# Cross attention: the next batch's context split by halves of its columns, key and value groups moved by one or two steps

## The diff under test

The context of the next batch comes in eight parts instead of four pieces: part `k` holds two tiles (`k % 4`) by one half of the columns (376 for parts 0 to 3, 374 for parts 4 to 7), in six slots of the buffer that held three pieces. POOL makes the high half of parts 0 and 4 and the low halves of all eight; ACT makes the other six high halves; DVE makes none. The low columns are overwritten after keys(3, 0), the high columns after keys(3, 1). The last values group moves from before step 0 into step 0; keys(1, 0) moves from step 0 to the end of the batch before; keys(0, 0) of the next batch moves from step 7 to step 6, keys(0, 1) from the end to step 7. DVE's inverses of step 6 stand where those of the other steps do. The first batch's context is loaded and split as before.

```diff
-    EARLY = [("keys", 0, 0), ("keys", 0, 1), ("values", 0)]
-    order = [("values", t) for t in range(1, MT)]
+    EARLY = [("keys", 0, 0), ("keys", 0, 1), ("keys", 1, 0), ("values", 0)]
+    BETWEEN = [("values", MT - 1), ("keys", 1, 1), ("keys", 2, 0), ("keys", 2, 1), ("keys", 3, 0), ("keys", 3, 1),
+               ("keys", 0, 0), ("keys", 0, 1)]
+    order = [("values", t) for t in range(1, MT - 1)]
     for h in range(NH):
-        order += [("keys", h // 2 + 1, h % 2)] if h < NH - 2 else []
+        order += [BETWEEN[h]]
         order += [("product", h - 2)] if h >= 2 else []
-        order += [("keys", 0, 0)] if h == NH - 1 else []
         order += [("transposes", h - 1, n) for n in range(MT // 2)] if h >= 1 else []
-    order += [("keys", 0, 1), ("product", NH - 2)] + [("transposes", NH - 1, n) for n in range(MT // 2)]
+    order += [("keys", 1, 0), ("product", NH - 2)] + [("transposes", NH - 1, n) for n in range(MT // 2)]
     order += [("values", 0), ("product", NH - 1)]
...
-        raw = m.sb("raw", [128, 3, CHUNK, CTX_LEN])
+        raw = m.sb("raw", [128, 3, CHUNK * KW])
...
+        CONTEXT0 = 1
+        PARTS = 2 * NC
+        SLOTS_RAW = 6
+
+        def part(k):
+            s, n = k // NC, k % NC
+            cols = slice(0, HALF) if s == 0 else slice(HALF, CTX_LEN)
+            slot = k % SLOTS_RAW
+            source = raw[:, slot // 2, (slot % 2) * CHUNK * HALF:(slot % 2 + 1) * CHUNK * HALF]\
+                .rearrange("p (t s) -> p t s", t=CHUNK)[:, :, 0:cols.stop - cols.start]
+            rows = slice(n * CHUNK, (n + 1) * CHUNK)
+            return source, ctx_hi[:, rows, cols], ctx_lo[:, rows, cols], cols
...
             def load_context(b):
-                for n in range(NC):
-                    wait_buffer(context_round(b), n)
-                    sp.dma_start(piece(context_round(b), n)[0], ctxT[bass.ds(b, 1), :, n * CHUNK:(n + 1) * CHUNK, :]
-                                 .rearrange("o p t s -> p (o t) s")).then_inc(raw_loaded[n], 16)
+                for k in range(PARTS):
+                    source, _, _, cols = part(k)
+                    n = k % NC
+                    wait_slot(b, k)
+                    sp.dma_start(source, ctxT[bass.ds(b, 1), :, n * CHUNK:(n + 1) * CHUNK, cols]
+                                 .rearrange("o p t s -> p (o t) s")).then_inc(part_loaded[k], 16)
...
# POOL
             def body(b, more):
                 for h in range(NH):
+                    normalise(b, h)
+                    if more and h == NH - 4:
+                        pool.wait_ge(ring_full, number(b, "keys", 3, 0) + 1)
+                        part_split_hi(b + 1, 0)
+                        for k in range(NC):
+                            part_split_lo(b + 1, k)
                     if more and h == NH - 3:
-
                         pool.wait_ge(ring_full, number(b, "keys", 3, 1) + 1)
-                        split_hi(context_round(b + 1))
-                    normalise(b, h)
-                    if more and h == NH - 3:
-                        split_lo(context_round(b + 1))
+                        part_split_hi(b + 1, NC)
+                        for k in range(NC, 2 * NC - 2):
+                            part_split_lo(b + 1, k)
+                    if more and h == NH - 2:
+                        for k in range(2 * NC - 2, 2 * NC):
+                            part_split_lo(b + 1, k)
...
# ACT
                 for h in range(NH):
-                    if more and h == NH - 1:
-                        split_hi(context_round(b + 1), 3)
                     exponents(b, h)
-                    if h < NH - 2:
-                        keys(b, h // 2 + 1, h % 2)
+                    if more and h in (NH - 3, NH - 2):
+                        part_split_hi(b + 1, (h - NH + 3) * NC + 3)
+                    if BETWEEN[h][0] == "values":
+                        values(b, MT - 1)
+                    elif BETWEEN[h] not in EARLY:
+                        keys(b, *BETWEEN[h][1:])
+                    elif more:
+                        keys(b + 1, *BETWEEN[h][1:])
                     if h >= 2:
                         product(b, h - 2)
-                    if h == NH - 1 and more:
-                        keys(b + 1, 0, 0)
                     if h >= 1:
                         transposes(b, h - 1)
-
-                    if more and h in (NH - 3, NH - 2):
-                        split_hi(context_round(b + 1), h - NH + 4)
+                    if more and h in (NH - 4, NH - 3):
+                        for n in (1, 2):
+                            part_split_hi(b + 1, (h - NH + 4) * NC + n)
...
# DVE
                     maxima(b, h)
-                    if more and h == NH - 2:
-                        split_lo(context_round(b + 1), 1)
-                    if more and h == NH - 1:
-                        split_lo(context_round(b + 1), 2)
-                        split_lo(context_round(b + 1), 3)
-                    if h != NH - 2:
-                        inverses(b, h)
+                    inverses(b, h)
...
# PE, in keys: the next batch's low halves are waited for by both halves of pair 0
-                    if pair == 0 and n == 0 and c % CHUNK == 0:
+                    if pair == 0 and c % CHUNK == 0:
                         if isinstance(b, int) and b == 0:
-                            wait_split(pe, WK, c // CHUNK)
-                        wait_split(pe, context_round(b), c // CHUNK)
+                            if n == 0:
+                                wait_split(pe, WK, c // CHUNK)
+                                wait_split(pe, CONTEXT0, c // CHUNK)
+                        else:
+                            pe.wait_ge(part_lo, part_count(b, n * NC + c // CHUNK))
```

More of the change, by code:

```diff
@@ L630, in cross_attention @@
     BEFORE = JOBS - PLACE["keys", 0, 0]
+    LEFT = 1 + MT // 2
+    GAP = LEFT + 1
     FIRSTS = sum(job[0] != "keys" for job in order)
@@ L668, in cross_attention @@
         pool_hi, pool_lo = m.sem("pool_hi"), m.sem("pool_lo")
+        part_loaded = [m.sem(f"part_loaded{k}") for k in range(2 * NC)]
+        part_hi, first_hi, part_lo = m.sem("part_hi"), m.sem("first_hi"), m.sem("part_lo")
         key_first = m.sem("key_first")
@@ L716, in cross_attention, with part_count @@
         WK, WV = 0, 2
-        def context_round(b):
-            return 1 if isinstance(b, int) and b == 0 else b + 2
+        CONTEXT0 = 1
[9 more added lines that the diff above has]
+            return source, ctx_hi[:, rows, cols], ctx_lo[:, rows, cols], cols
+        def part_count(b, k):
+            return (b - 1) * PARTS + k + 1
         def piece(rnd, n):
-            buf = raw[:, n % 3]
+            width = FEAT if rnd in (WK, WV) else CTX_LEN
+            buf = raw[:, n % 3, 0:CHUNK * width].rearrange("p (t f) -> p t f", t=CHUNK)
             size = CHUNK * FEAT
@@ L729, in piece @@
                 buf = stage_v[:, 3 * size:3 * size + CHUNK * CTX_LEN].rearrange("p (t s) -> p t s", t=CHUNK)
-            part = slice(n * CHUNK, (n + 1) * CHUNK)
-            if isinstance(rnd, int) and rnd in (WK, WV):
+            rows = slice(n * CHUNK, (n + 1) * CHUNK)
+            if rnd in (WK, WV):
                 hi, lo = (wk_hi, wk_lo) if rnd == WK else (wv_hi, wv_lo)
-                return buf[:, :, 0:FEAT], hi[:, part, :], lo[:, part, :]
-            return buf, ctx_hi[:, part, 0:CTX_LEN], ctx_lo[:, part, 0:CTX_LEN]
+                return buf, hi[:, rows, :], lo[:, rows, :]
+            return buf, ctx_hi[:, rows, 0:CTX_LEN], ctx_lo[:, rows, 0:CTX_LEN]
         def loaded(rnd, n):
@@ L756, in wait_buffer, with wait_slot @@
             def wait_buffer(rnd, n):
[L758 to L761, removed]
+                if rnd == WV:
+                    wait_split(sp, *((rnd, 0) if n == 3 else (CONTEXT0, n)))
+            def wait_slot(b, k):
+                if k >= SLOTS_RAW:
+                    sp.wait_ge(part_lo, part_count(b, k - SLOTS_RAW))
+                elif isinstance(b, int) and b == 1:
+                    wait_split(sp, WV, (3, 1, 2)[k // 2])
                 else:
-                    wait_split(sp, rnd - 1, 3 if n == 0 and not (isinstance(rnd, int) and rnd == 2) else n)
+                    sp.wait_ge(part_lo, part_count(b - 1, k + SLOTS_RAW if k + SLOTS_RAW < PARTS else k))
             def load_weights(rnd, cols):
@@ L770, in load_weights, with load_context0 @@
                                  .rearrange("(t p) n -> p t n", p=128)).then_inc(loaded(rnd, n)[0], 16)
+            def load_context0():
+                for n in range(NC):
+                    sp.dma_start(piece(CONTEXT0, n)[0], ctxT[0, :, n * CHUNK:(n + 1) * CHUNK, :]).then_inc(raw_loaded[n], 16)
             def load_context(b):
-                for n in range(NC):
-                    wait_buffer(context_round(b), n)
-                    sp.dma_start(piece(context_round(b), n)[0], ctxT[bass.ds(b, 1), :, n * CHUNK:(n + 1) * CHUNK, :]
```

(100 more changed lines are left out.)

## The computation

```python
b, n, _ = t.shape                      # x: (8, 224, 512), context: (8, 750, 1024)
q = _split_heads(jnp.einsum('bnd,df->bnf', x, Wq))          # 16 heads of 64
kv = jnp.einsum('bmc,cf->bmf', context, Wkv)
k, v = jnp.split(kv, 2, axis=-1)
...
k = jnp.concatenate((nk, k), axis=-2)  # one null key and value more: 751 keys
v = jnp.concatenate((nv, v), axis=-2)
sim = jnp.einsum('bhid,bhjd->bhij', q * scale, k)
attn = jax.nn.softmax(sim, axis=-1)
out = jnp.einsum('bhij,bhjd->bhid', attn, v)
```

## The kernel as it stood

| what | us |
| --- | --- |
| three runs: median (lowest to highest) | 2699.83 (2694.93 to 2700.45) |
| the profiled execution: own time, and span of its records | 2691.08, 2689.5 |
| TensorE (PE) busy in the span | 2329.4 (87%) |
| VectorE (DVE) busy | 1472.1 (55%) |
| ScalarE (ACT) busy | 1055.0 (39%) |
| GpSimd (POOL) busy | 704.4 (26%) |
| cross attention, both halves | from about 320 to about 2023 |

### One profiled run, no edit

How to read it: one execution, slowest core, us unless ns; L and a number is a source line. 1 busy time by engine, 2 the same in 40 slices (tenths; PEclk the granted TensorE clock), 3 DMA queues, 4 the chain that set the end, 5 groups by cost and what they waited for, 6 DMA issues and landing times. The chain is left out here.

```text
span 2689.5 us, 40452 instructions
## 1 busy us (share of the span) xinstructions
PE 2329.4 (87%) x13671; PEld 2077.3 (77%) x13671; DVE 1472.1 (55%) x2802; ACT 1055.0 (39%) x1975; POOL 704.4 (26%) x749
## 2 busy tenths in 40 slices
PE   6999599999999999959999999999996947888870
PEld 5999588989988989848898898998995735666660
DVE  4444346547547547454564654754755865555545
ACT  2111124435435335333452443543533105665651
POOL 4666412212112113131221221211211313333330
PEclk9999799999999999969999999999998968998995
DMA  6777522021021121021201202102103425656327
GB/s 232 256 252 241 201 80 66 1 66 33 33 66 25 41 66 25 7 104 60 67 20 46 63 3 66 32 35 66 25 8 121 124 105 199 238 189 222 110 94 223
DMA packets 116579, 263.13 MB, mean 98 GB/s; under 512 B 15124, under 2 KB 56196, under 8 KB 114340
## 3 DMA queue, kind: packets, MB, share of 16 engines
q1 hardware_dynamic: 96052, 189.05, 22.0%
q0 software_dynamic: 20192, 72.89, 7.9%
q10 hardware_dynamic: 272, 0.39, 0.0%
HBM read 273.17 MB, written 70.91 MB: 128 GB/s over the span
## 5 line engine op out<-in xcount | busy, mean ns | idle before, releaser
L836 POOL TENSOR_SCALAR xa_probs<-xa_probs,xa_stat 112x752 f32<-112x752 f32 x256 | 227.9, 894 | 1207.3 <-DVE xa_stat L1022 1207.3
L89 PE MATMUL xa_ring<-xa_ctx_hi,xa_wk_hi 128*128 128x376 f32 x1024 | 349.9, 342 | 66.2 <-POOL xa_ctx_lo L824 49.0
L90 PE MATMUL xa_ring<-xa_ctx_lo,xa_wk_hi 128*128 128x376 f32 x1024 | 346.8, 339 | 0.0
L91 PE MATMUL xa_ring<-xa_ctx_hi,xa_wk_lo 128*128 128x376 f32 x1024 | 345.9, 338 | 0.0
L981 DVE TENSOR_TENSOR xa_v<-xa_ring,xa_v 128x512 fp32r<-128x512 f32 x96 | 66.4, 692 | 451.9 <-ACT xa_v L873 443.3
L89 PE MATMUL xa_ring<-xa_wv_hi,xa_ctx_hi 128*128 128x512 f32 (+1 forms) x768 | 306.4, 399 | 4.4 <-DVE xa_k L989 3.4
L898 ACT ACTIVATE xa_probs<-xa_scores,xa_stat 112x752 f32<-112x752 f32 x256 | 227.4, 889 | 205.6 <-DVE xa_stat L1012 199.1
L90 PE MATMUL xa_ring<-xa_wv_lo,xa_ctx_hi 128*128 128x512 f32 (+1 forms) x768 | 302.9, 394 | 0.0
L91 PE MATMUL xa_ring<-xa_wv_hi,xa_ctx_lo 128*128 128x512 f32 (+1 forms) x768 | 302.4, 394 | 0.0
L89 PEld LDWEIGHTS xa_ring<-xa_ctx_hi,xa_wk_hi 128*128 128x128 f32 x1024 | 196.9, 192 | 74.3 <-issue 49.4
L873 ACT CAST xa_v<-xa_ring 128x512 fp32r<-128x512 f32 x96 | 56.3, 587 | 497.9 <-PE xa_ring L91 408.3
(11 more groups left out here) (271 smaller groups left out, 5209.3 us busy)
## 6 DMA issues: line engine op xcount, KB each, us to landing
ex_w<-w_split_scratch SPq DMA_DIRECT2D x43, 2048.0 KB
xa_raw<-in_ctxT_dram SPq DMA_DIRECT2D x62, 750.0 KB, 6.0
ex_w_raw<-in_L_ffn_W_dram SPq DMA_DIRECT2D x43, 1024.0 KB
w_split_scratch<-sa_e_split POOLq DMA_DIRECT2D x32, 1024.0 KB, 5.3
sa_e_raw<-in_L_ffn_W_dram POOLq DMA_DIRECT2D x32, 512.0 KB, 6.9
xa_q_raw<-qT_scratch SPq DMA_DIRECT2D x32, 448.0 KB, 6.5
qT_scratch<-sa_xq SPq DMA_DIRECT2D x8, 896.0 KB, 5.5
oT_scratch<-xa_oT SPq DMA_DIRECT2D x16, 448.0 KB, 3.1
```

The lines of the kernel that those rows point to most:

```text
L89: pe.matmul(out, stat_hi, mov_hi, start=first, stop=False)
L90: pe.matmul(out, stat_hi, mov_lo, start=False, stop=False)
L91: return pe.matmul(out, stat_lo, mov_hi, start=False, stop=last)
L836: pool.tensor_scalar(probs[:, h % 2, j, 0:KW], probs[:, h % 2, j, 0:KW], stat[:, h, j, 3:4], 1.0, ALU.mult, ALU.mult).then_inc(probs_ready, 1)
```

## Expected

The prediction took TensorE to bound the cross attention; 14 transitions x 3.5 us of removed idle time give 49 us, so 2699.8 - 49 is about 2650 us, 8 times in 10 between 2637 and 2674.

## On the chip

The kernel now needs 2.7% less time.

| | us |
| --- | --- |
| before, median (lowest to highest) | 2700.14 (2694.93 to 2704.46) |
| after, median (lowest to highest) | 2626.16 (2622.96 to 2632.31) |
| ratio, 95% interval | 0.973 (0.9704 to 0.9755) |
| profiled execution of after: own time, span | 2624.68, 2623.2 |

The kernel is 74 us faster. A batch in the steady part takes 98.31 us (POOL's first normalisation comes at 981.51 us in one batch and at 1079.82 us in the next) where it took 103.70: 5.39 us less, and 14 such batches (seven in each half of the heads) make 75.5 us. All 14 agree: 103.6 to 103.8 us before, 98.3 after. So the gain is the steady part's.

The account below looks back on a forecast made before the run.

Parts of the forecast that it names:

- The bound: Cross attention: TensorE bounds it at its upper clock level, idle for 4.59 of a batch's 103.70 us.
- 14 x 3.5 us: From step 6 on: about 3.5 of 3.97 us idle go in each of 14 transitions, 49 us in all.
- The cause: Step 6: nothing between its scores and product, so TensorE waits for transposed probabilities; part of 3.97 us idle.
- DVE's relief: From step 6 on: three low halves of 1.72 us, 5.2 us a batch, leave DVE, busy 19.1 of 24 us.
- POOL's margins: Steps 4 to 7: first four low halves end 2 us before keys(0, 0), the last a good microsecond before keys(0, 1).
- The strongest way to the other side: POOL's waiting low halves delay normalisation of heads 5, 6; transposes stall TensorE 5 us a batch: about 2705 us; slower 0.07.
- What stays: Steps 0 to 5: the idle 0.62 us, mostly scores(2) behind keys(1, 1), stays.

## Afterwards

### Why the prediction had the direction and not the size

A batch ends in eight steps, one for each head: in each, TensorE makes the head's scores, the product of the head two before and the transposes of the head before, and a group of keys can stand between the scores and the product.

The main cause of the measured 74 us: at the end of each batch's heads TensorE went from scores(7) straight into product(5), which needs probabilities whose transposes had been issued just before, and stood still for 2.15 us on record; with a key group of the next batch between the two, TensorE works while ScalarE (ACT) and VectorE (DVE) take the transposes out. Putting that one group ahead of product(5), and nothing else of the new order, took the kernel with the new split from 2682.3 to 2639.0 us. The group must be ready for it, which is what the split by halves is for: the same swap with the old split made the kernel slower, 2721.0 us against 2699.7 for the kernel before timed beside it, and the new order with the split begun one step later took 2768.7 us. The split without any of the new order brought some 14 us (2682.3 against 2696.1 for the kernel before beside it).

Point by point:

- **The bound was right.** The prediction had TensorE bound the cross attention. 14 batches x 5.39 us of shorter period are 75.5 us, the whole gain.
- **The size was wrong: the term "14 x 3.5 us" was measured at 14 x 5.39.** The prediction took the gain of a batch to be the idle time that TensorE shows (3.97 us from step 6 on, of which 3.5 were to go), in 14 batches 49 us. The idle time that went was 3.88 us, so 0.38 us x 14 = 5 us were missed there. The rest, 1.51 us x 14 = 21 us, was counted as busy time in the profile of before. The records around one stop of before show how (start, us, line, operation, [idle before]):

```profile
1062.63 0.33 PE L90 MATMUL xa_ring<-xa_ctx_lo,xa_wk_hi 128*128 128x376 f32 x1
1062.80 0.33 PE L91 MATMUL xa_ring<-xa_ctx_hi,xa_wk_lo 128*128 128x376 f32 x1
1063.78 0.44 PE L89 MATMUL xa_ring<-xa_ctx_hi,xa_wk_hi 128*128 128x376 f32 x1 [0.66 <-DVE xa_ctx_lo L972]
1064.06 0.33 PE L90 MATMUL xa_ring<-xa_ctx_lo,xa_wk_hi 128*128 128x376 f32 x1
1064.23 0.34 PE L91 MATMUL xa_ring<-xa_ctx_hi,xa_wk_lo 128*128 128x376 f32 x1
```

  A matmul is on record for 0.33 us, but in a running chain the next one starts 0.17 us after it. At the stop the starts are 0.98 us apart, 0.81 more than in the chain, and the first start behind it comes 0.28 us before the second, 0.11 more. So the stop cost 0.92 us and shows as 0.66: some 0.26 us of it lie under the records. Before had five stops that the change removed (0.20, 2.15, 0.66, 0.33 and 0.55 us of idle, 3.89 in all), so 5 x 0.26 = 1.3 us, most of the 1.51. This is worked out from the records; no run was made for this term alone, but the kernels whose clock stayed up bear it out: with one stop in a batch (the change), three (six low halves back on DVE), three (the old order with that one group moved), four (the old order with the new split) and six (before) TensorE was busy for 97.60, 98.04, 98.21, 98.41 and 99.11 us, 0.2 to 0.3 us more for each stop. The Trainium skill, in "Perfetto Trace Analysis", section "Identifying the Most-Contended Engine", says that TensorE's matmul busy share is no good measure of how near it is to its limit and names in its place the share of the peak arithmetic and the busy share of the weight loads. This case agrees: the weight loads took 90.30 us a batch before and 90.51 after, so their share of the period rose from 87.1% to 92.1%, and the period less the weight loads fell by 5.6 us, near the 5.39 that the period fell.
- **The cause was named one place off.** The prediction put the long wait for transposed probabilities down to step 6, which had no group. The stop in step 6 was 0.20 us; the one of 2.15 us stood in step 7, where the group there was stood behind the product. With step 6 left empty and that group put first, 43 us came. The empty step has a part in it all the same: scores(6) came right before product(4), so the maxima and exponents of head 6 stood ahead of transposes(5) on DVE and ACT, and these were taken out 2.12 us later than the transposes of the step before (with the new split and the old order; the stops there were 2.32 and 0.20 us). No kernel with a group in step 6 alone was run, so whether that would have been enough stays open.
- **DVE's relief was a part only.** The prediction counted 5.2 us a batch taken from DVE. Six of the eight low halves put back on DVE, 5.5 us a batch, cost 12 us of the 74 with the new order kept (2637.9 us). With the old order and no low half on DVE the stop before product(5) was still 2.32 us, but other work stood ahead of the transposes there. In the kernel before, DVE's low half of the context ended at 1057.27 us and held up the taking out by some 0.8 of the 2.15 us; that is an estimate (DVE began 1.37 us after ACT there, and 0.56 us after it in step 6).
- **POOL's margins were right.** The prediction let POOL's low halves end just before TensorE wants them: "2 us before keys(0, 0) wants the first" was 1.87 us (1023.18 against 1025.05), "a good microsecond" before keys(0, 1) was 1.35 (1034.76 against 1036.11), although a low half took 1.81 us and not half of 3.13.
- **The strongest way to the other side did not come.** It was that low halves hold up the normalisation of the probabilities behind them in POOL's queue, so that the transposes stall TensorE by 5 us a batch. Normalisation does stand behind low halves there, but TensorE stopped nowhere from step 6 on (23.00 us busy of 23.00). Its price of about 2705 us doesn't add up either: 14 x 5 us on top of the old gap make about 2770 us. A later start costs by another way: with the split one step later TensorE waits for the low halves themselves, 6.6 us a batch in front of the key groups, and the kernel takes 2768.7 us.
- **What stays was right.** The prediction left the idle time of steps 0 to 5 as it was. The wait of scores(2) for keys(1, 1), 0.6 us a batch, is there after the change too.

### What to carry to other kernels

For an engine whose records overlap, count a stop by the starts around it, not by the idle time that the profile shows: here each stop cost some 0.26 us more than its idle time, and five of them hid about a quarter of the gain. Before a step's operand is blamed on a busy engine, look at what the waiting engine could do in between: a group that is ready, put between the request and its use, was worth over three times as much as taking some 5 us of work a batch from the engine that ended the wait. And such a group has to be made ready earlier first; moved alone, it only carried the wait along and made it longer.

### What the runs showed of the hardware

- A stop of 2.15 us left TensorE's granted clock at 1.00, its upper level of 2.4 GHz; behind a stop of 3.65 us (the swap in the kernel before) and one of 3.4 us (the split one step later) it was at 0.50, 1.2 GHz, for over 3 us and for some 6 us, and matmuls of 376 columns started 0.31 us apart and not 0.17. In the kernel with the split one step later TensorE's busy time grew by 4.25 us a batch over the change (97.60 to 101.85), and by an estimate from these starts (6 us at 0.31 and not 0.17) some 2.7 of them lie there.
- On POOL half the columns took more than half the time for a subtraction of two operands, 1.81 us for 752 elements of a partition and 3.13 for 1500, and about half plus a little for a rounding of one operand, 0.82 and 1.44 us. The Trainium skill, in "GPSIMD Engine Reference", section "Elementwise — side-by-side cycle accounting", measures a two-operand fp32 addition of 2048 elements at 1.96 times VectorE's time, and calls GpSimd's cost for an element the floor of two operands read in turn through one port. Here a subtraction of 1500 elements took 3.13 us on POOL and 1.72 on DVE, 1.8 times, so this case agrees roughly with the ratio; no run here shows the port.
